# Gate and up projections by seven block products, with down as a stage of its own

### Which function is being tuned?

```python
x = x + L0(x)          # dense 512x512 plus 8 gated experts of rank 16
x = x + L1(x)          # dense 512x512 + bias + an adapter of rank 16 for each sequence
def L2(x):             # ids: one adapter slot for each of the 8 sequences
    def lora_add(base, inp, A, B):
        t = einsum('bri,bni->bnr', A[ids], inp)
        return base + einsum('bor,bnr->bno', B[ids], t) * 0.5
    gate = lora_add(x @ W_gate.T, x, A_gate, B_gate)     # 512 -> 1376
    up   = lora_add(x @ W_up.T,   x, A_up,   B_up)
    act  = silu(gate) * up
    return lora_add(act @ W_down.T, act, A_down, B_down) # 1376 -> 512
x = x + L2(x)
x = x + L3(x)          # an adapter of rank 16 for each sequence
```

### What was edited?

Gate and up of a tile form one product of a 2 x 2 block matrix of weights (gate or up, by half of the contraction) and a 2 x 2 block matrix of x (half of the contraction, by half of the tokens). It is computed by seven block products (Winograd's form of Strassen's algorithm) of 6 matmuls each, for both token halves at once, so gate and up weights are loaded once. GpSimd forms the sums of weights (S1 to S4) and of x (T1 to T4); ScalarE keeps three of the block products, VectorE and GpSimd add the blocks up. The activations of all tiles stay in SBUF, and down runs afterwards as a second stage over 22 tiles. The adapter rows for gate and up are gathered into DRAM and loaded tile by tile; SBUF is laid out by hand. The core of the diff:

```diff
+PAIRED = (0, 2, 1, 3)
+SUMS = ("T1_0", "T2_0", "T3_0", "T4_0", "T1_1", "T2_1", "T3_1", "T4_1")
 SyncE:
+            load_wgu(0)
+            gather_b2()
...
+            for f in range(2, NF):
+                load_wgu(f)
+                load_gs(f)
+            for m in range(3):
+                load_dn(m)
+            sp.wait_ge(gate0_done, NF)
+            sp.wait_ge(bdn_gathered, BATCH * 16)
+            for q in range(4):
+                sp.dma_start(bdn_raw[quad(q)], bdn_dram[:, :]).then_inc(bdn_in, 16)
+            sp.wait_ge(p7_done, NF)
+            gather(sp, l3a, 2, a_cols(a_raw[1], KR), a3_in)
+            gather(sp, l3b, 2, b_rows(1), b3_in)
+            for m in range(3, NF):
+                load_dn(m)
+            sp.wait_ge(b_lo_done, 2)
+            sp.wait_ge(up1_part, NF)
             for h in range(HALVES):
                 stack13(b3_stack, 1, h, b3_stacked)
+            for m in range(NF, TILES):
+                load_dn(m)
 TensorE:
+            def seventh(f, which, w, operand, start):
+                for i in range(2):
+                    cols = slice((w - 1) * QU + i * P, (w - 1) * QU + (i + 1) * P)
+                    last = product(bank_of(which, f)[:], ws[:, f % 2, 0, cols], ws[:, f % 2, 1, cols], *operand(i),
+                                   start and i == 0, False)
+                return last
...
+            def p2(f):
+                pe.wait_ge(s1_kept, f + 1)
+                seventh(f, BANK_P1, G1, lambda i: (xb[:, 0, 2 + i, :], xb[:, 1, 2 + i, :]), False)
+                pe.wait_ge(gs_lo, f + 1)
+                adapt(f, BANK_P1, 0, 0).then_inc(gate0_done, 1)
...
+            p1(0)
+            p1(1)
+            pe.wait_ge(tgu_hi, TGU_HI)
+            pe.wait_ge(tgu_lo, 1)
+            p2(0)
+            p2(1)
+            split_wait("T1_1")
+            p5(0)
+            p5(1)
+            split_wait("B22_1")
+            pe.wait_ge(x_added, added(3, 3))
+            t_of_x(bank[BANK_TGU[1]], agu_stack, 1, ...).then_inc(tgu_done, 1)
+            split_wait("T3_1")
+            p7(0)
+            p6(0)
+            pe.wait_ge(tgu_hi, 2 * TGU_HI)
+            pe.wait_ge(tgu_lo, 2)
+            p3(0)
+            split_wait("T4_1")
+            p4(0)
+            up1_adapter(0)
...
+            for f in range(2, NF):
+                p1(f)
+                p5(f)
+                p7(f)
+                p6(f)
+                p2(f)
+                p3(f)
+                p4(f)
+                up1_adapter(f)
+            down_blocks(0)
+            down_t(0)
+            for m in range(1, NF):
+                down_t(m)
+                down_blocks(m)
...
 ScalarE:
+            split_operand("B12_0")
+            split_operand("B22_0")
+            split_operand("T1_0")
+            split_operand("B12_1")
+            split_operand("T1_1")
+            stack_tgu(0)
+            split_operand("B22_1")
+            split_operand("T3_0")
+            keep_s1(0)
+            split_operand("T2_0")
+            split_operand("T2_1")
+            split_operand("T3_1")
+            keep_s1(1)
...
+            for f in range(2, NF):
+                if f + 1 < NF:
+                    split_w(f + 1)
+                keep_s1(f)
+                keep_s5(f)
+                keep_s7(f)
...
+                silu_0(f)
+                silu_1(f)
 VectorE:
+            add_x(3, 1)
+            split_operand("B12_1")
+            split_operand("T1_1")
             mask_tgu(0)
             lo_tgu(0)
+            add_x(3, 3)
+            split_operand("B22_1")
...
 GpSimd:
+            def sum_w(f):
...
+                nc.gpsimd.tensor_tensor(w[:, S1], w[:, U0], w[:, U1], ALU.add).then_inc(s13_ready, 1)
+                sub(w[:, S3], w[:, G0], w[:, U0])
+                pool.wait_ge(s13_ready, f + 1)
+                sub(w[:, S2], w[:, S1], w[:, G0]).then_inc(s2_ready, 1)
+                pool.wait_ge(s2_ready, f + 1)
+                sub(w[:, S4], w[:, G1], w[:, S2]).then_inc(s_ready, 1)
+            def sum_rest(f):
...
+                nc.gpsimd.tensor_tensor(s5, s5, s7, ALU.add).then_inc(s57_done, 1)
+                pool.wait_ge(s57_done, f + 1)
+                nc.gpsimd.tensor_tensor(s5, s5, s1[f % 2], ALU.add).then_inc(rest_done, 1)
```

More of the change, by code:

```diff
@@ L68, with at @@
 BELOW_ALL = -3.0e38
-BANK_GATE, BANK_UP = 0, 1
-BANK_LAST_T = (3, 2)
 BANK_OUT = 4
+BANK_P1, BANK_P6, BANK_P5, BANK_P7 = 0, 1, 2, 3
+BANK_DOWN = ((4, 5, 6, 7), (1, 2, 3, 0))
+BANK_T_DOWN = (0, 4)
+BANK_TGU = (2, 7)
+BANK_T6 = 5
+BANK_LAST_T = (5, 6)
+PAIRED = (0, 2, 1, 3)
+SPLITS = ("B12_0", "B22_0", "T1_0", "B12_1", "T1_1", "B22_1", "T3_0", "T2_0", "T2_1", "T3_1", "T4_0", "T4_1")
+SUMS = ("T1_0", "T2_0", "T3_0", "T4_0", "T1_1", "T2_1", "T3_1", "T4_1")
+U0, U1, G0, G1, S1, S2, S3, S4 = range(8)
+KB = 1024
+BASE = 16512
 def build(nc, xt, w0, ab0, w1, bias1, l1a, l1b, w2, l2a, l2b, l3a, l3b, lang, ids, const, out):
     with ExitStack() as ctx:
-        def sb(name, cols, dt, rows=P):
-            return ctx.enter_context(nc.sbuf_tensor(name, [rows, cols], dt))
+        def at(name, kb, cols, dt, rows=P):
+            return nc.alloc_sbuf_tensor_at(name, [rows, cols], dt, offset=BASE + int(kb * KB))[:]
         def sem(name):
@@ L103, in build @@
[L103 to L112, removed]
@@ L136, in build @@
+        router = few("router", KD * 2 * E, F32R)
         logits_t = t_own[0:2 * E, :]
[L137 to L141, removed]
+        bias1_sb = few("bias1_sb", KD)
+        lang_sb = few("lang_sb", BATCH, I32)
+        lang_f = few("lang_f", BATCH)
+        ids_sb = few("ids_sb", 3 * BATCH, I32, 1)
@@ L464, in adapter1 @@
                              True).then_inc(block_done, 1)
-                for o in range(KD):
-                    if h == 1 and o == KD - 1:
+                for j, o in enumerate(order):
+                    if h == 1 and j == KD - 1:
                         pe.wait_ge(agu_placed, 1)
-                        tgu_of(0)
-                    pe.wait_ge(x_added, KD * (u - 1) + o + 1)
+                        pe.wait_ge(x_lo, KD * 3)
+                        t_of_x(bank[BANK_TGU[0]], agu_stack, 0, lambda k, c: xb[:, c, k, :]).then_inc(tgu_done, 1)
+                    pe.wait_ge(x_added, added(u - 1, o))
@@ new lines, in down_t @@
+            def down_t(m):
+                h, f = divmod(m, NF)
+                pe.wait_ge(adn_placed, m + 1)
+                pe.wait_ge(act_lo, m + 1)
+                if m == 0:
+                    pe.wait_ge(silu0_done, NF)
+                elif m == NF:
+                    pe.wait_ge(x_added, added(4, 0))
+                last = lora_in(bank[BANK_T_DOWN[h]], lambda p: adn[:, m % 2, p],
+                               lambda c, p: actv[m % 3][:, c, pair(p)], f == 0, f == NF - 1)
+                last.then_inc(t_done if f == NF - 1 else t_added, 1)
@@ new lines, in down_block @@
+            def down_block(m, o):
+                h, f = divmod(m, NF)
+                if m == 0:
+                    pe.wait_ge(act_done, 2 * (NF - 1))
+                elif m == NF:
+                    pe.wait_ge(act_done, 2 * NF)
+                    if o == 3:
+                        pe.wait_ge(t_masked, T_ORDER.index(4) + 1)
+                s = m % 3
+                return product(bank[BANK_DOWN[h][o]][:], dns[:, s, 0, blk(o)], dns[:, s, 1, blk(o)],
+                               actv[s][:, 0, :], actv[s][:, 1, :], f == 0, False)
@@ L526, in early_adapter @@
-            def early_adapter(blocks):
-                t_stacked(6)
-                for o in blocks:
-                    if o >= 2:
-                        pe.wait_ge(early_added, o - 1)
-                    for p in range(NP):
-                        last = nc.tensor.matmul(bank[o % 2][:, pair(p)], b3_stack[:, p, blk(o)], t_stack[:, 0, pair(p)],
-                                                start=p == 0, stop=p == NP - 1, skip_group_check=True)
-                    last.then_inc(early_done, 1)
@@ L537, in last_adapter @@
-            def last_adapter():
-                for p in range(NP):
-                    pe.wait_ge(t_hi, LAST_T + p)
-                    pe.wait_ge(t_lo, LAST_T + p)
-                    for o in LAST_ORDER:
-                        if p == 0:
-                            pe.wait_ge(x_added, 5 * KD + o + 1)
-                        last = nc.tensor.matmul(bank[BANK_OUT + o][:, pair(p)], b3_stack[:, NP + p, blk(o)],
-                                                t_stack[:, 1, pair(p)], start=p == 0 and o not in X_IN_PSUM,
-                                                stop=p == NP - 1, skip_group_check=True)
-                        if p == NP - 1:
-                            last.then_inc(block_done, 1)
@@ new lines, in _ @@
+            down_blocks(0)
[3 more added lines that the diff above has]
+                down_blocks(m)
+            pe.wait_ge(bdn_lo, 1)
+            t_stacked(4)
+            for o in range(KD):
+                down_adapter(0, o)
+            down_blocks(NF)
+            down_t(NF)
```

(249 more changed lines are left out.)

906 lines of the change are left out of this document (415 added, 491 removed).

### What does the profiler show before the change?

The page is one execution under the profiler, slowest core; times in us unless marked ns, Lnnn a source line. Parts: engine busy times, 40 slices in busy tenths (PEclk is TensorE's granted clock), DMA queues, the critical chain, the costliest instruction groups (busy, mean ns, idle before and its releaser), DMA issues.

```text
span 296.7 us, 4399 instructions
## 1 busy us (share of the span) xinstructions
PE 289.1 (97%) x1399; PEld 240.1 (81%) x1399; DVE 154.9 (52%) x251; ACT 120.6 (41%) x186; POOL 44.3 (15%) x156
## 2 busy tenths in 40 slices
PE   7999999999999999999999999999999999999993
PEld 5677788888888888888888888888888888888981
DVE  3687976987984324344224336864443243331573
ACT  4753538758853222232223353642422153232102
POOL 0144605020001101111101110311071111011000
PEclk9999999999999999999999999999999999999999
DMA  5959991023435243772283244332433564300024
GB/s 168 376 174 164 154 188 46 0 89 125 143 85 194 75 141 118 173 232 52 42 251 124 53 139 151 120 113 66 141 125 97 166 181 141 126 15 0 0 105 180
DMA packets 19602, 37.33 MB, mean 126 GB/s; under 512 B 5890, under 2 KB 11650, under 8 KB 19330
## 3 DMA queue, kind: packets, MB, share of 16 engines
q1 hardware_dynamic: 18946, 35.63, 40.6%
q0 software_dynamic: 640, 1.51, 3.3%
HBM read 26.12 MB, written 2.10 MB: 95 GB/s over the span
## 4 chain that ended last, share of the span: by engine, by line
PE 83%; DVE 7%; ACT 4%; DMA 2%; issue 2%; SPq 0%; DVEq 0%
PE bank L332 23%; PE bank L333 23%; PE bank L334 23%; PE bank L344 6%; PE bank L351 4%; DMA b<-in_w 2%; DVE x_split L838 2%; DVE b L838 2%; PE bank L593 1%; PE bank L372 1%; DVE x_sum L900 1%; ACT gu_stack L609 1%; ACT x_split L609 1%; ACT b L609 1%; DVE x_sum L902 1%
## 5 line engine op out<-in xcount | busy, mean ns | idle before, releaser
L332 PE MATMUL bank<-x_split,w_split 128*128 128x512 f32 x240 | 94.4, 393 | 0.8 <-DVE w_split L838 0.7
L333 PE MATMUL bank<-x_split,w_split 128*128 128x512 f32 x240 | 93.8, 391 | 0.0
L334 PE MATMUL bank<-x_split,w_split 128*128 128x512 f32 x240 | 93.4, 389 | 0.0
L332 PEld LDWEIGHTS bank<-x_split,w_split 128*128 128x128 f32 x240 | 45.1, 188 | 10.7 <-issue 2.0
L334 PEld LDWEIGHTS bank<-x_split,w_split 128*128 128x128 f32 x240 | 45.1, 188 | 9.6
L333 PEld LDWEIGHTS bank<-x_split,w_split 128*128 128x128 f32 x240 | 45.2, 188 | 8.1
L1161 POOL CAST adn<-a2dn 128x64 fp32r (+1 forms) x88 | 23.0, 305 | 190.4 <-PE bank L334 178.5
L974 DVE TENSOR_TENSOR agu<-bank,agu 128x512 f32<-128x512 f32 x22 | 15.2, 690 | 52.8 <-PE bank L351 52.8
L609 ACT ACTIVATE act_ring<-agu 128x512 fp32r<-128x512 f32 x22 | 13.9, 632 | 59.5 <-DVE agu L974 59.5
L838 DVE TENSOR_TENSOR w_split<-stage,w_split 128x1024 fp32r<-128x1024 f32 x22 | 27.0, 1225 | 17.3 <-ACT w_split L609 17.3
L332 PE MATMUL bank<-act_ring,ab_split 128*128 128x512 f32 x88 | 34.5, 392 | 0.0
(11 more groups left out here) (113 smaller groups left out, 298.8 us busy)
## 6 DMA issues: line engine op xcount, KB each, us to landing
stage<-in_w SPq DMA_DIRECT2D x22, 768.0 KB, 4.4
gu_stack<-b SPq DMA_DIRECT2D x88, 64.0 KB, 2.0
x_sum<-in_xt SPq DMA_DIRECT2D x8, 256.0 KB, 7.1
out_t<-x_sum SPq DMA_DIRECT2D x8, 256.0 KB, 2.1
b<-in_l2b SPq DMA_DIRECT2D x8, 208.0 KB, 8.5
stage<-in_l2a POOLq DMA_DIRECT2D x8, 152.0 KB, 10.7
b<-in_w SPq DMA_DIRECT2D x4, 256.0 KB, 6.9
a2dn<-in_w SPq DMA_DIRECT2D x1, 1024.0 KB, 9.4
```

What stands on the lines that cost most here:

```text
L332: nc.tensor.matmul(psum, w_hi, x_hi_, start=start, stop=False, skip_group_check=True)
L333: nc.tensor.matmul(psum, w_hi, x_lo_, start=False, stop=False, skip_group_check=True)
L334: return nc.tensor.matmul(psum, w_lo, x_hi_, start=False, stop=stop, skip_group_check=True)
```

### What were the times without the change?

| what | value |
|---|---|
| median of 3 runs | 298.18 us (297.93 to 298.55) |
| profiled execution | 298.38 us, span 296.7 us |
| TensorE (PE) busy | 289.1 us, 97% |
| VectorE (DVE) busy | 154.9 us, 52% |
| ScalarE (ACT) busy | 120.6 us, 41% |
| GpSimd (POOL) busy | 44.3 us, 15% |
| granted TensorE clock | 1.0 over the span |
| weight tile load, 768 KB | 4.4 us from issue to landing |

### Faster or slower?

The kernel now needs 7.0% more time.

The changed kernel takes 320.07 us (317.34 to 323.16, 4 runs) against 298.34 us: ratio 1.070, 95% interval 1.0625 to 1.0774. The range given, 296.5 to 305.5 us, does not hold it. These three scatter by 3.5 us, the runs of the kernel before by 0.6 us.

The account below looks back on a forecast made before the run. The prediction took TensorE to bound the kernel where the change acts. From 298.34 us it took off 15.0 us for 66 fewer products and added 18.3 us net, mostly waits at two seams: 301.5 us, range 296.5 to 305.5.

Parts of the forecast that it names:

- the two seams: Opening of the seven-product tiles, 8.2 us lost, and start of the down stage, fourth down weight load ready at 20 us.
- +18.3 net: Opening 8.2 us, down stage start 9.8 and 0.7 us, less 0.4 us for the last layer's early adapters.

Follow-up runs that it names:

- the three edits: Changed kernel with the second tile's weight split later, the opening reordered and last-layer gathers spread behind down loads: 301.07 us, 1.008 of the kernel before.

### Why was the prediction wrong?

The direction was right and two of the holes were named; the size was not: 3 us slower were forecast, 21.0 us were measured. Two steps failed: the prediction put the losses at the two seams alone, and a third hole opened in layer 1, 5.8 us of waiting; and it left the slow clock out of the sum, which cost about 6.5 us.

**The main cause** of the measured outcome is queue order at the joints of the new schedule. Work that TensorE needs soon stands, in the in-order program of another engine, behind work that it needs later. TensorE idles 28.3 us more than before and behind three holes runs at half clock (0.50, some 13 us of work in all), which eats the 15 us that the seven products save and 21 us more. Shown by moving the work and leaving it all in: with SyncE's gathers for the last layer spread between the down weight loads alone the kernel took 306.2 us, 13.1 us less than the changed kernel; with that, ScalarE's early weight split moved back, the opening reordered and one split of VectorE moved forward it took 296.6 us, 22.7 us less than the changed kernel and 0.6% faster than the kernel before.

Point by point:

- *15.0 us saved by 66 matmuls fewer in the seven-product tiles.* Right: 201.5 us of tile passes became 186.8 us. The gain is 14.7 us.
- *The seven-product tile fits beside the other engines.* Right. A tile takes 10.54 us against 10.5 us. VectorE is busier than the 7 us counted, about 8.3 us a tile (15.8 of 20 us from 140 to 160 us), still below the tile.
- *Second seam, at the start of the down stage: 9.8 us and 0.7 us of waiting, as the fourth down weight load stands behind 16 gathers.* Right: 10.7 and 0.4 us. The two sets of eight gathers took 8.1 and 7.9 us of SyncE's queue; the load left 16.3 us after the first down product (15.7 us were counted) and was being split 2.8 us later (2.4 us to its landing were the author's estimate, without a row). It is the largest single loss.
- *Opening, the first two seven-product tiles: 8.2 us, as ScalarE copies out the first kept block product (S1) only behind its stacking and splits.* Right, and close in size: 6.2 us of waiting for S1 (6 us were counted), 1.3 us for the adapter stack, and 1.5 us in two small waits, 9.0 us in all. ScalarE took S1 right behind five stacking passes and two splits, as counted. What the account did not see is that VectorE's queue ends nearly as late. Its passes were counted at 0.69 us, and beside GpSimd's sums some took 1.2 to 1.8 us; the adapter rows of the second tile stand behind them all. With S1 taken earlier alone, the time fell by only 0.6 us and TensorE waited 5.3 us for those rows.
- *"The losses lie at the two seams": nothing is lost ahead of the opening.* This is the first step that failed. The prediction began its account at the last layer-1 product, although the diff puts weight splits, a GpSimd sum and 16 gathers with 16 copies in front of them into layer 1. There TensorE waited 5.8 us in one place. With the weight split moved back alone the wait fell to 0.2 us and the time by 4.6 us.
- *The clock "could add 2 us to each gap", kept out of the sum.* This is the second. TensorE's busy time fell by 7.6 us where 14.7 us of work had gone: 7.1 us of slower work. By the granted clock, 0.50 behind three holes, TensorE worked there for about 3.4, 5.3 and 4.3 us, half of which is lost: 6.5 us. The kernel before ran at 1.00 over its profiled span. The reason is the idling, as the largest hole shows: with dummy matmuls in it the clock stayed at 1.00 and the next down tile took 3.3 instead of 5.3 us. The time of the run with the dummy matmuls was 320.3 us, so what the clock costs at the end of the kernel is not shown by it.
- *The last layer's early adapters, moved out of the tail, give back 0.4 us.* Not measured by itself; a new wait of 1.1 us for the stacked t, ahead of down's adapter, outweighs it.

The sum in the terms measured, for the spans of the two profiled executions: 296.7 - 14.7 (tiles) + 28.3 (idle) + 7.1 (slower work) = 317.4 us. The last term is what the busy time leaves over; the slow clock explains 6.5 us of it, and the other 0.6 us are not assigned. The prediction had -15.0, +18.3 net and no clock. Of the 10 us of idle time that it lacked, 5.8 us are the layer-1 hole and 0.8 us the opening; the others are waits of 1 to 2 us at tile three and at down's adapter, and small differences. By the trace, slow VectorE passes make most of the 1.7 us wait at tile three: the split of its weights took 3.14 us beside GpSimd's sums, and the same pass took 2.02 us at 65.1 us with GpSimd idle.

What stays open: how long the opening would be if VectorE were free of GpSimd's sums was not tried; that the slow passes matter for it rests on the trace. Nor does a run show by itself what the 16 gathers and 16 copies ahead of the second tile's weights cost.

### What carries over to other kernels?

Saved matmuls are only worth what the joints of the new schedule leave. Walk through each joint queue by queue, the DMA-issuing one included, and ask of every item what it stands in front of: here 16 gathers at 1 us each cost nearly the whole 14.7 us of a cleverer product, and putting them between the loads gave 13.1 us back. Start that walk where the diff first adds work, not where the new stage starts. Where TensorE will idle for several microseconds, put the slow clock behind the gap into the sum, from the nearest rows at half clock: here it read 0.50 behind waits of 5.8, 6.2 and 10.7 us, for 3.4 to 5.3 us of matmuls each.

### What did the runs show of the hardware?

GpSimd and VectorE slowed each other in the changed kernel, by the kind of operand. Groups of the changed kernel from 120 to 210 us: a VectorE operation that reads two SBUF tensors, one that reads PSUM and SBUF, and one of GpSimd's two sums of 128x512; busy us, mean ns, idle before.

```profile
L1173 DVE TENSOR_TENSOR acts<-acts,g 128x512 f32<-128x512 f32 x9 | 9.9, 1102 | 0.0
...
L1158 DVE TENSOR_TENSOR acts<-bank,u 128x512 f32<-128x512 f32 x9 | 6.2, 690 | 6.8 <-PE bank L421 6.8
...
L1425 POOL TENSOR_TENSOR s<-s,s 128x512 f32<-128x512 f32 x8 | 12.9, 1616 | 27.1 <-ACT s L863 27.1
```

The operation with both inputs in SBUF takes 1.10 us in the mean, and 0.68 us at 124.3 us, with GpSimd idle; the one with an input in PSUM keeps its 0.69 us, at 141.9 us for one with GpSimd's sums of weights beside it. GpSimd's sum takes 1.30 us alone (at 109.2 us) and 1.62 us in the mean here.

The changed kernel's time scatters by 3.5 us (317.3 to 320.8) and that of the kernel with the three edits by 0.6 us (300.8 to 301.4). The layer-1 hole is a part of it: in the traces of four kernels that have the same code there, TensorE waited 5.8, 5.8, 4.9 and 4.3 us. The runs do not say what else makes it so.
